# Router steps beside expert blocks: a wider spread, a borrowed bank and five position products

## What was changed

The steps of a router beside the blocks go from seven blocks (k 0 to 6) to nine (0 to 8). The normalisation moves up to k 1; transposes, logits and their copies move back by one; the position products move from k 4, the block in which VectorE makes the one-hot rows, to k 6, one block after them; slots and weights are two blocks later. The position products leave the router's bank for that of the down product that is free then, with a wait for the copy of block `b - LAG - 1` ahead of them and one for the read of the positions ahead of the next down product in that bank. On VectorE the block's `parted` comes ahead of the router steps. Fourteen products of 8 columns become five, of 40, 32, 24, 16 and 8, over a one-hot tile with one more column group of zeros; this holds for all 64 routers. GpSimd takes the reciprocal deviations three sequences ahead.

```diff
-        oh16 = sb("oh16", [P, NT, E], F16)
+        oh16 = sb("oh16", [P, NT + 1, E], F16)
...
+        def places_bank(s):
+            return YB + (1 + APART * (s - JOIN) + 6 + 1) % 2
...
-            return [(s, b - 1 - APART * (s - JOIN)) for s in range(JOIN, SEQS) if 0 <= b - 1 - APART * (s - JOIN) <= 6]
+            return [(s, b - 1 - APART * (s - JOIN)) for s in range(JOIN, SEQS) if 0 <= b - 1 - APART * (s - JOIN) <= 8]
...
                 pe.wait_ge(s_roh, nth(f, s))
-                for k in range(NT + 1):
-                    o = PS[:, b, k * E:(k + 1) * E]
-                    for i in range(k):
-                        ins = mm(o, ones16[:], oh16[:, i], start=i == 0, stop=i == NT - 1 or (k == NT and i == NT - 1))
-                    if k < NT:
-                        ins = mm(o, below[:], oh16[:, k], start=k == 0, stop=True)
+                mm(PS[:, b, 0:(NT + 1) * E], below[:], flat(oh16[:]), start=True, stop=False)
+                for d in range(1, NT + 1):
+                    ins = mm(PS[:, b, d * E:(NT + 1) * E], ones16[:], flat(oh16[:, 0:NT + 1 - d]), start=False, stop=d == NT)
                 ins.then_inc(s_rps, 1)
...
-                        if k == 2:
+                        if k == 3:
                             if s > JOIN:
-                                pe.wait_ge(s_rpr, nth(f, s - 1))
+                                pe.wait_ge(s_rlr, nth(f, s - 1))
                             router_in(f, s, RB)
-                        if k == 3:
+                        if k == 4:
                             router_logits(f, s, RB)
-                        if k == 4:
-                            pe.wait_ge(s_rlr, nth(f, s))
-                            router_positions(f, s, RB)
+                        if k == 6:
+                            pe.wait_ge(s_yev, blk(f, b - LAG - 1))
+                            router_positions(f, s, places_bank(s))
...
+                    for s, k in beside(f, b):
+                        if k == 7:
+                            pe.wait_ge(s_rpr, nth(f, s))
                     if b >= LAG:
                         down(b - LAG)
...
-                        if k == 3:
+                        if k == 4:
                             router_inT(f, s, RB)
-                        if k == 5:
+                        if k == 6:
                             router_exp(f, s)
...
-                router_rstd(f, JOIN)
-                router_rstd(f, JOIN + 1)
+                for s in range(JOIN, JOIN + 3):
+                    router_rstd(f, s)
                 for s in range(JOIN, SEQS):
                     scatter(f, s, 0, range(NT))
-                    if valid(s + 2):
-                        router_rstd(f, s + 2)
                     scatter(f, s, 1, range(NT))
+                    if valid(s + 3):
+                        router_rstd(f, s + 3)
...
-                        if k == 2:
+                        if k == 1:
                             router_norm(f, s)
-                        if k == 4:
+                        if k == 5:
                             router_top(f, s, RB)
...
-                        if k == 5:
-                            router_slots(f, s, RB)
-                        if k == 6:
+                        if k == 7:
+                            router_slots(f, s, places_bank(s))
+                        if k == 8:
                             router_weights(f, s)
...
                     if b + 1 < NBLK:
                         turned(b + 1)
+                    if 1 <= b <= NBLK:
+                        parted(b - 1)
                     beside_block(b)
...
-                    if 1 <= b <= NBLK:
-                        parted(b - 1)
```

More of the change, by code:

```diff
@@ L1393, in router_places @@
                     v.wait_ge(s_rps, nth(f, s) - 1)
-                vec.tensor_tensor(oh16[:], oh2[:, 0], oh2[:, 1], ALU.add).then_inc(s_roh, 1)
+                vec.tensor_tensor(oh16[:, 0:NT], oh2[:, 0], oh2[:, 1], ALU.add).then_inc(s_roh, 1)
             def router_diff(f, s):
@@ L1531, in routers @@
             def routers(f):
+                if f == 0:
+                    link(vec.memset(oh16[:], 0.0))
                 for i in range(-1, JOIN + 1):
```

## The computation

```python
def _L0_ffn_ref(inputs, router_w, w1, w3, w2):      # hidden 256
    logits = x @ router_w
    top_vals, top_idx = jax.lax.top_k(logits, K)    # K = 2, E = 8
    importance = jax.nn.softmax(top_vals.astype(jnp.float32), axis=-1)
    gate = jax.nn.silu(jnp.einsum('th,ehf->etf', x, w1))
    up = jnp.einsum('th,ehf->etf', x, w3)
    expert_out = jnp.einsum('etf,efh->eth', gate * up, w2)
    out = jnp.einsum('te,eth->th', combine, expert_out)
...
def _L1_ffn_ref(x, Wg, bg, W1, b1, W2, b2):         # hidden 512
    gate_scores = jax.nn.softmax(x @ Wg + bg, axis=-1)
    topk_scores, topk_idx = jax.lax.top_k(gate_scores, TOP_K)
    topk_scores = topk_scores / (jnp.sum(topk_scores, axis=-1, keepdims=True) + 1e-08)
    for e in range(NUM_EXPERTS):
        h = jax.nn.gelu(x @ W1[e] + b1[e])
        y = h @ W2[e] + b2[e]
        output = output + y * combine_w[..., e:e + 1]
...
x = x + 0.5 * _L0_ffn_ref(_layernorm(x), ...)       # ffn(0)
x = x + _L0_attn_ref(_layernorm(x), ...)            # attention(0), window 32
x = x + 0.5 * _L0_ffn_ref(_layernorm(x), ...)       # ffn(1)
x = x + 0.5 * _L1_ffn_ref(_layernorm(x), ...)       # ffn(2)
x = x + _L1_attn_ref(_layernorm(x), ...)            # attention(1), full
x = x + 0.5 * _L1_ffn_ref(_layernorm(x), ...)       # ffn(3)
```

## Baseline

| what | value |
|---|---|
| time, median of three | 2979.1 us |
| profiled execution: its time, its span | 2979.83 us, 2978.1 us |
| TensorE busy | 2356.8 us, 79% |
| VectorE busy | 2184.6 us, 73% |
| ScalarE busy | 1632.4 us, 55% |
| GpSimd busy | 1531.5 us, 51% |

### Profiler output for the unedited kernel

One profiled execution on the slowest core, in us unless ns is written; L12 is line 12 of the kernel. 1 busy time (PEld: TensorE's weight loads), 2 busy tenths in 40 slices (PEclk: granted clock), 3 DMA queues, 4 the chain that ended last, 5 costly groups with the idle time before them and its releaser, 6 DMA issues.

```text
span 2978.1 us, 74414 instructions
## 1 busy us (share of the span) xinstructions
PE 2356.8 (79%) x24646; PEld 1532.5 (51%) x24646; DVE 2184.6 (73%) x6265; ACT 1632.4 (55%) x3370; POOL 1531.5 (51%) x1644
## 2 busy tenths in 40 slices
PE   1378949999999588327897599999999999959990
PEld 1267727777777477226786133333333333328880
DVE  2677757778876566668876588888888888836775
ACT  0246615555555366125575177666676767637770
POOL 4763054666644577673301745655655552146871
PEclk9999969999999799658899599999999999979995
DMA  9134322323321343323322211111111111012326
GB/s 174 41 109 119 90 80 75 84 79 80 85 70 43 97 121 104 96 82 103 101 84 62 63 34 48 46 41 40 46 53 40 38 45 42 15 36 78 87 84 179
DMA packets 250055, 222.86 MB, mean 75 GB/s; under 512 B 67078, under 2 KB 230668, under 8 KB 249164
## 3 DMA queue, kind: packets, MB, share of 16 engines
q1 hardware_dynamic: 216028, 148.82, 18.6%
q0 software_dynamic: 33664, 69.27, 7.9%
HBM read 114.00 MB, written 107.53 MB: 74 GB/s over the span
## 4 chain that ended last, share of the span: by engine, by line
PE 50%; DVE 17%; POOL 12%; issue 9%; DMA 5%; ACT 5%; SPq 2%; DVEq 0%; POOLq 0%; ACTq 0%
POOL choice_outputs L1183 9%; PE PS L567 9%; PE PS L764 8%; PE PS L571 6%; PE PS L733 5%; PE PS L712 5%; PE PS L660 4%; DVE mxs L1654 3%; DVE xr L1346 3%; ACT arena L913 2%; PE PS L782 2%; PE PS L716 2%; PE PS L720 2%; POOL slot_inputs L1174 2%; PE PS L741 1%
## 5 line engine op out<-in xcount | busy, mean ns | idle before, releaser
L1031 ACT ACTIVATE arena<-PS 128x512 f32<-128x512 f32 (+1 forms) x1344 | 700.6, 587 | 299.2 <-PE PS L733 177.3
L1174 POOL DMA_INDIRECT slot_inputs<-xs,slots x512 | 511.1, 998 | 442.7 <-PE PS L733 223.4
L1654 DVE TENSOR_REDUCE mxs<-PS 128x1 f16<-128x512 f32 x1024 | 651.2, 686 | 119.3 <-PE PS L712 109.4
L1248 POOL DMA_INDIRECT G<-block_outputs,places x256 | 252.8, 988 | 523.6 <-DMA block_outputs<-arena 286.7
L712 PE MATMUL PS<-w,q 96*128 96x512 f16 x1024 | 400.6, 392 | 39.0 <-DVE mxs L1654 37.3
L733 PE MATMUL PS<-q,w 100*128 100x512 f16 x1024 | 393.7, 387 | 18.4 <-ACT arena L1031 18.2
L913 ACT ACTIVATE arena<-PS 128x256 f16<-128x256 f32 (+2 forms) x586 | 256.9, 440 | 251.8 <-PE PS L571 188.4
L1183 POOL DMA_INDIRECT choice_outputs<-arena x284 | 325.2, 1145 | 134.7 <-issue 82.8
L1658 DVE TENSOR_REDUCE mxs<-PS 128x2 f16<-128x320 f32 x512 | 243.3, 492 | 116.9 <-PE PS L720 111.7
L571 PE MATMUL PS<-ident,arena 128*128 128x128 f32 x1084 | 205.4, 292 | 139.0 <-DMA arena<-slot_inputs 85.1
L970 ACT ACTIVATE arena<-PS,b1c 128x256 f32<-128x256 f32 x568 | 222.5, 474 | 97.8 <-PE PS L567 66.9
(11 more groups left out here) (216 smaller groups left out, 4311.2 us busy)
## 6 DMA issues: line engine op xcount, KB each, us to landing
arena<-slot_inputs SPq DMA_DIRECT2D x284, 129.0 KB
block_outputs<-arena SPq DMA_DIRECT2D x142, 128.0 KB, 1.7
qk_parts<-qk SPq DMA_DIRECT2D x64, 256.0 KB, 2.4
G<-choice_outputs SPq DMA_DIRECT2D x64, 256.0 KB
q<-qk_parts SPq DMA_DIRECT2D x128, 96.0 KB
slot_inputs<-xs,slots POOLq DMA_INDIRECT x512
qk_parts<-qk SPq DMA_DIRECT2D x64, 128.0 KB, 2.4
W<-qk_parts SPq DMA_DIRECT2D x128, 48.0 KB
```

What stands on the lines that cost most here:

```text
L1031: activate(pT[:, u % PTR, 0:n], PS[:, SC0 + u % NSC[a], 0:n], ACT.Exp, scale=SCALE).then_inc(s_pe, 1)
L1174: g.indirect_dma_start(Xs, bass.IndirectOffsetOnAxis(ap=slots[:, s, c, k:k + 1], axis=0), xs[:, n % XSR, c if f % 2 else 0, k], None).then ...
L1248: g.indirect_dma_start(G[:, s % 2, k, c], None, Ys, bass.IndirectOffsetOnAxis(ap=places[:, s, c, k:k + 1], axis=0))\
L1654: vec.tensor_reduce(mxs[:, m % 2, p % NT, QROWS + col:QROWS + col + 1], PS[:, MX0 + u % NMX], AX, ALU.max)\
```

## Forecast, written ahead of the run

VectorE was taken as the limit of the second expert stretch, with neither engine full in the first. Terms -1 + 6 - 1 - 4 - 1 = -1 us gave 2978 us, 2966 to 2992 eight times in ten.

## Timing with the edit

Change in run time: +1.0%.

The changed kernel takes 3006.1 us, the median of eight runs (3003.6 to 3009.2), against 2976.9 us for the kernel before (eight runs). The ratio is 1.010, with a 95% interval of 1.0089 to 1.0111: about 29 us slower, where 2978 us was forecast. The profiled execution took 2999.6 us, the shortest of the ten on record (span 2997.9 us), so its stages together are about 20 us longer than those of the kernel before, rather than 29.

A forecast was written before the change was run, and what follows sets the result against it.

The forecast's parts named there:

- reordering on the full VectorE could only win: Second expert stretch beside the routers: VectorE is the limit, no work is removed, so reordering wins only idle time, about 1 us.
- the borrowed bank ties TensorE to the output copy and costs 6 us: Second expert stretch: TensorE waits for the previous block's output copy before transposes; 1.5 us in four of six sequences, 6 us lost.
- The prediction's way to the slower side: Borrowed bank puts TensorE and VectorE in lockstep in all twelve overlapped sequences, 1.5 to 2 us each: 2993 us; slower has 0.28.
- the first expert stage gains 1 us: First expert stretch, neither engine full: one-hot wait goes, 4 us; waits for output bank and positions return perhaps 3; net 1 us.
- the position products gain 5 us: Attention stages: five wider products take about 0.25 us, not 0.49; 4 us gained in the second, perhaps 1 in the first.
- the later listing of the last blocks costs nothing: Last blocks listed two blocks later: about three blocks of slack left, nothing charged.

## Looking back

### Why the prediction was wrong

The kernel became 1.0% slower, 3006.1 us against 2976.9, where no change (2978 us, up to 2992) was forecast. The main cause is the exchange on VectorE: the split of a block's activations into two halves moved from behind the router step to ahead of it. Made alone, on the kernel that had only the five wider products, it took the time from 2965.7 to 3009.5 us; undone alone in the changed kernel it gave back 20.3 us. The second cause is the borrowed bank: made without that exchange it costs 15.4 us.

How the exchange costs in `ffn(2)`: behind each router step the split was 1.7 us of VectorE's own work that needed nothing of TensorE's newest products. During it TensorE made the position products and the next block's transposes and ScalarE copied them, so that VectorE waited 0.21 us for that copy. It also stood ahead of the output copy, whose address comes from a table by a register. With the split ahead, VectorE goes from the router step almost straight to the output copy and the next block. With that order alone added to the five products it idles 0.4 to 0.9 us ahead of the output copy and 1.0 to 1.7 us for the transposes. Over four router periods that is 4.4 us in place of none, and 10.2 us in place of 2.9, and a period takes 20.4 us in place of 17.0. In `ffn(0)`, which grew from 219.2 to 238.2 us by it, TensorE waited 14.2 us for VectorE's one-hot rows in place of 5.0, and VectorE 7.7 us ahead of the split in place of 2.4. The waits are shown; that the one ahead of the output copy is the fetch of the address is inferred from the order of the instructions, and no run isolated it.

- *That reordering on the full VectorE could only win, and at most its little idle time, about 1 us.* This is the step that failed. VectorE was rightly named the limit of the second expert stretch, with 27.85 of 30 us busy, but the sum counted only what a better order could win. An order can lose more than the idle time that is left, when it uncovers a wait. The order had no term for a loss in the sum, and cost 30.8 us in the kernel that had only the spread of the router steps and the five products (2970.4 to 3001.2 us), and 20.3 where the borrowed bank was there too (2985.8 to 3006.1). The 1 us was low as well: 2.15 us idle in 30 are about 7 over the 100 us beside the routers; this did not decide.
- *That the borrowed bank ties TensorE to the output copy and costs 6 us.* The mechanism is in the trace: the products wait 3.74 us for that copy, and VectorE then 2.19 us for the transposes. But the tie was not new. The kernel before waited 3.69 us for the same kind of copy, one step later, behind the next block's transposes; what the bank did was to move the wait ahead of them. The size was low: the bank, added to spread and products with the order as before, costs 15.4 us (2970.4 to 2985.8). Together with the order it adds only 5.0 (3001.2 to 3006.1). In `ffn(2)` it adds 10.6 us even then (306.7 to 317.3), as much as the order does; but `ffn(0)` is 5.2 us shorter with it (230.5 to 225.3). There TensorE waited 14.5 us for the one-hot rows without the bank; with it the position products come one block later and do not wait for them, only 7.4 us for ScalarE's output copies. So in `ffn(2)`, where most was lost, bank and order weigh the same, and the order is the larger cause by what it does to `ffn(0)`. The prediction's way to the slower side, the two engines in lockstep by the bank at 2993 us, lies above what bank and spread gave without the order, 2985.8 us; what took the kernel past it was the order, which no rival named.
- *That the first expert stage gains 1 us.* It lost 5.4. With the order undone it took 219.3 us, as before (219.9), so that the forecast of about no change fits the rest of the change: TensorE's 5.4 us of waits for the one-hot rows had given way to 6.6 us for output copies. The order is the loss here too.
- *That the position products gain 5 us.* The sign was right; alone they gave 12.7 us. Their own time was rightly estimated: the five take 0.26 us where the fourteen took 0.49. In the kernel before, the last of the fourteen starts 0.32 us after the first, 25 ns from start to start. The Trainium skill, page "TensorE: Matmul & The Clock Gate", under "Wait — 56ns, not 53.3ns?", says that starts of matmuls are never closer than about 25 ns however few columns they have; the trace agrees. Nine fewer starts are by estimate about 0.22 us, or 14 us over 64 routers if all of it counted. In the second attention the wider products shortened the stage from 1014.6 to 1006.3 us, 0.5 us a sequence, more than the products' own 0.2. The granted clock there was 0.97 before and 0.99 with them over the same 900 us; that the products raised it, and that it makes up the rest, was not isolated.
- *That the later listing of the last blocks costs nothing.* Right in the first stage: it took 218.5 us with spread and later listing but neither bank nor order, and 219.2 with the products alone. In `ffn(2)` the same pair is 292.1 and 288.2 us. These 4 us, and 4.8 us in the whole time, belong to the spread; which part of it was not separated. The two kernels ran at different times, and against the kernel before, run beside each, the spread's price comes out at 10 us; the same holds for the other differences here that start from 2970.4 us, and for the 43.8 us: they are uncertain by some 6 us. The two expert stages alone give 44.3 us for the order on the five products, 26.6 for it in the spread kernel and 15.4 for the bank.

The window of 1700 to 2600 us of the kernel before, and of the one with the products alone (the window, its length, then busy us and instructions of TensorE, its weight loads, VectorE, ScalarE and GpSimd; the third number from the end is the granted clock):

```profile
1700.00:2600.00 900.00, 858.02 (x5420) 319.23 (x5419) 774.80 (x1827) 625.48 (x1209) 460.98 (x552) 0.97 0.14 41
```

```profile
1700.00:2600.00 900.00, 853.67 (x5343) 315.45 (x5346) 783.50 (x1843) 629.85 (x1219) 462.35 (x554) 0.99 0.14 41
```

TensorE does less, and VectorE and ScalarE get through more in the same 900 us (1843 instructions for 1827, 1219 for 1209).

### What to carry to other kernels

On a full engine, work that depends on nothing new is a cover. Before it is moved ahead of other work, ask what the engine will do in the round trip that follows that work, to TensorE, to ScalarE and back, and whose input comes later by it. Putting the block's own chain first sounds harmless, but here moving 1.7 us of cover per block of `ffn(2)`, and 0.7 us in `ffn(0)`, cost 43.8 us. Undo such a change in its parts and in pairs, and read each undoing by stage: giving up the bank gave back 5 us alone, 15.4 when the order was undone too, and the 5 were 10.6 won in one stage and 5.2 lost in another. And small products repeated for indexing can be worth merging: fourteen into five gave 12.7 us of 2978.

### What was not expected of the hardware

An output copy on VectorE, whose address is taken from a register, had 0.4 to 1.0 us of idle ahead of it (7.3 us in 13 blocks from 1335 to 1500 us, with order and spread and without the bank), where it followed a chain of short dependent instructions. It had none where a 1.2 us instruction or four of 0.3 us came before. TensorE's granted clock was lower where it waited more: over a router period it was 0.81 in the kernel before, with TensorE busy 13.0 of 16.7 us, and 0.74 in the changed kernel, with 13.4 of 21.65. There 24 down products took 1.51 us in one block and 2.74 in another, behind a wait of 3.6 us; the two durations go with the engine's two levels, 2.4 and 1.2 GHz. What the lower clock cost by itself no run isolated; it lengthened what VectorE waited for.
